# Leaky ReLU on ScalarE, mask and minimum in one VectorE step, head sums on VectorE from pair 2, and an unsplit last projection, in a four-layer graph attention kernel

**Profile.** How to read it: one execution, slowest core, us unless ns; L and a number is a source line. 1 busy time by engine, 2 the same in 40 slices (tenths; PEclk the granted TensorE clock), 3 DMA queues, 4 the chain that set the end, 5 groups by cost and what they waited for, 6 DMA issues and landing times. The chain is left out here.

```text
span 189.5 us, 5674 instructions; the slowest of 8 cores (187.1 to 189.5 us)
## 1 busy us (share of the span) xinstructions
PE 181.7 (96%) x1746; PEld 168.1 (89%) x1746; DVE 157.4 (83%) x675; ACT 139.1 (73%) x458; POOL 78.7 (42%) x90
## 2 busy tenths in 40 slices
...
GB/s 143 216 180 203 224 200 190 55 0 3 3 0 9 24 5 0 3 79 4 37 150 96 3 0 55 5 0 5 0 5 0 0 3 61 2 0 61 55 0 111
...
## 3 DMA queue, kind: packets, MB, share of 16 engines
...
## 5 line engine op out<-in xcount | busy, mean ns | idle before, releaser
L789 ACT ACTIVATE te_sb<-te_sb,nmax 128x128 f32<-128x128 f32 x128 | 45.2, 399 | 1.7 <-DVE nmax L1089 1.6
L1089 DVE CUSTOM_DVE_ANT_0 te_sb<-ps,pair_bias_sb 128x128 f32<-128x128 f32 x128 | 28.7, 285 | 1.4 <-PE ps L600 1.2
L733 ACT ACTIVATE e_sb<-leaky_sb,nmax 128x128 f32<-128x128 f32 x48 | 18.8, 395 | 8.8 <-DVE nmax L993 4.6
L1263 POOL TENSOR_TENSOR x<-o_sb,x 128x512 f32<-128x512 f32 (+1 forms) x9 | 10.5, 1166 | 34.2 <-DVE o_sb L1144 30.2
L719 ACT ACTIVATE xhi<-ps 128x512 fp32r<-128x512 f32 (+1 forms) x25 | 14.5, 581 | 8.9 <-PE ps L507 8.9
L611 PE MATMUL ps<-table,te_sb 128*128 128x128 f32 x128 | 18.2, 274 | 0.2 <-DVE o_sb L1144 0.2
L767 ACT ACTIVATE ptm_sb<-ps 128x512 f32<-128x512 f32 (+1 forms) x32 | 16.9, 568 | 1.7 <-PE ps L611 1.6
L921 DVE TENSOR_TENSOR xlo<-ps,xhi 128x512 fp32r<-128x512 f32 (+1 forms) x25 | 16.6, 663 | 1.8 <-ACT xhi L719 1.5
L576 PE MATMUL ps<-fp_sb,pt_sb 128*128 128x256 f32 x64 | 16.4, 387 | 0.3 <-ACT pt_sb L743 0.3
L507 PE MATMUL ps<-table,x 128*128 128x128 f32 x96 | 14.9, 276 | 0.9 <-POOL x L1263 0.8
L611 PEld LDWEIGHTS ps<-table,te_sb 128*128 128x128 f32 x128 | 14.5, 141 | 1.3 <-issue 0.7
(11 more groups left out here) (136 smaller groups left out, 558.5 us busy)
## 6 DMA issues: line engine op xcount, KB each, us to landing
...
```

What stands on the lines that cost most here:

```text
L733: last = act.activation(at(e[n], pair)[:, g, :], at(lk[n], pair)[:, g, :], ACT.Exp, scale=scale, bias=at(nmax[n], pair)[:, g:g + 1], accum ...
L789: last = act.activation(at(te2, pair)[:, j, c, g, :], at(te2, pair)[:, j, c, g, :], ACT.Exp, scale=-1.0, bias=at(nmax2, pair)[:, j, c, g:g ...
L1089: last = dve.tensor_tensor_reduce(at(te2, pair)[:, j, c, g, :], bank_of(f"sc{j}", whole(pair))[:, (c * G + g) * P:(c * G + g + 1) * P], at ...
```

**Old kernel.**

| | before |
|---|---|
| median of 3 runs | 190.86 us (190.67 to 214.48) |
| profiled execution, its own time | 191.25 us |
| span of the slowest core, of all cores | 189.5 us, 187.1 to 189.5 us |
| TensorE busy | 181.7 us (96%), 1746 matmuls |
| VectorE busy | 157.4 us (83%) |
| ScalarE busy | 139.1 us (73%) |
| GpSimd busy | 78.7 us (42%) |
| VectorE, one head sum (L1115) | 571 ns mean, 20 of them |
| ScalarE, reading out a sum in layer 2 (L789) | 198 ns mean, 64 of them |
| GpSimd, the last residual sum (L1263), one graph | 0.73 us, at 179.19 |
| VectorE, a sum of the same shape (L1144), one graph | 0.42 us, at 178.68 |
| TensorE, 4 matmuls of 128x256 of unsplit float32 (L576) | 1.10 us, at 183.29 |

**Task.**

```python
def _L0_gnn_ref(feats, adj_mat, fc_w, fc_b, q_w, q_b, k_w, k_b):   # layer 3 has the same form
    feat_proj = jnp.einsum('bnh,oh->bno', feats, fc_w) + fc_b
    q = jnp.einsum('bnh,oh->bno', feat_proj, q_w) + q_b
    k = jnp.einsum('bnh,oh->bno', feat_proj, k_w) + k_b
    logits = q + jnp.swapaxes(k, 2, 1)
    masked = logits + (1.0 - adj_mat) * NEG_INF
    masked = jnp.where(masked >= 0, masked, LEAKY_SLOPE * masked)
    atten = jax.nn.softmax(masked, axis=-1)
    return jnp.einsum('bnm,bmh->bnh', atten, feat_proj) + feats

def _L1_gnn_ref(node_fts, rel_edges, Wq, bq, Wk, bk, Wc, gamma, beta):
    ...   # one head, masked softmax, context projection, residual, layer norm

def _L2_gnn_ref(x, adjacency, W_q, b_q, W_k, b_k, W_v, b_v, w_g, b_g):
    ...
    scores = jnp.einsum('bihd,bjhd->bhij', Q, K) / jnp.sqrt(jnp.float32(hd))   # 8 heads
    a = x @ w_g[:D]
    c = x @ w_g[D:]
    scores = scores + (a[:, :, None] + c[:, None, :] + b_g + jnp.log(adjacency + EPS))[:, None, :, :]
    attn = jax.nn.softmax(scores, axis=-1)
    out = jnp.einsum('bhij,bjhd->bihd', attn, V).reshape(B, N, D)
    return out + x
```

**Patch.** In layers 0 and 3 VectorE now adds the mask to the key terms with the sign turned and takes the row's minimum in one instruction for each graph (`masked_columns`); two small steps on one number for each row give the negated maximum of the leaky logits (`least_logits`, `leaky_maximum`). The query term and the leaky ReLU become one ScalarE activation, Prelu, for each graph (`leaky_logits`, now on ScalarE). In layer 2 VectorE sums the exponentials from pair 2 on in place of pair 4. For the last pair, layer 3's transposed x is copied once and multiplied with the unsplit weight, so that the low part isn't made, and VectorE adds the residual in front of it in place of GpSimd. Buffers of layer 3's projection and input go from 1 to 2 and from 2 to 3. All five order lists and the table of PSUM banks are written anew; the adjacency of pair 0 is now the first transfer of SyncE's list. Nothing else of the arithmetic changes. The lists and the banks are left out below, but for two lines of the lists.

```diff
--- before.py
+++ after.py
@@ -40,14 +40,14 @@
 SCALARS = ("L0_gnn_q_b", "L0_gnn_k_b", "L3_gnn_b_q", "L3_gnn_b_k", "L2_gnn_b_g")
 Q_B0, _, B_Q3, _, B_G2 = range(len(SCALARS))
 DIRECT = 2
-SUMMED = 4
+SUMMED = 2
 LAST = 7
 WARM = 10
 
 RINGS = {
     "x0": 3, "xt0": 3, "adj0": 2, "neg0": 4, "neg1": 2,
     "xs0": 2, "xs1": 2, "xs2": 2, "xs3": 2,
-    "fp0": 2, "fp3": 1, "x1": 2, "x2": 3, "x3": 2, "y": 2,
+    "fp0": 2, "fp3": 2, "x1": 2, "x2": 3, "x3": 3, "y": 2,
     "qk": 2, "lk": 2, "e": 2, "pt": 2,
     "xt1": 1, "tt1": 1, "xc1": 2, "sum1": 1, "gam1": 1,
     "qt2": 1, "kt2": 1, "v2": 2, "bias2": 2, "log": 2, "te2": 2, "ptm2": 1, "ot2": 1, "o2": 2,
...
@@ -182,11 +185,11 @@
 
     "hi0 hi1 hi2 hi3 lo0 "
 
-    "qk0 qk3 row1 mask1 ac2 leaky0 leaky3 max0 max3 exp0 exp1 exp3 rinv0 rinv1 rinv3 "
+    "qk0 qk3 row1 mask1 ac2 least0 least3 leaky0 leaky3 max0 max3 exp0 exp1 exp3 rinv0 rinv1 rinv3 "
 
     "full1 flag1 stats1 mean1 veps1 rstd1 normal1 scaled1 x2_ready "
 
-    "log_adj exp2_0 exp2_1 exp2_2 exp2_3 sums2 rinv2 x3_ready "
+    "log_adj exp2_0 exp2_1 exp2_2 exp2_3 sums2 rinv2 x3_ready last_x3 "
 
     "neg0 neg1"
 ).split()
@@ -273,10 +276,12 @@
         lk = {n: ring(f"leaky_sb{n}", "lk", [G, P]) for n in (0, 1, 3)}
         nmax = {n: ring(f"nmax{n}", "small", [G]) for n in (0, 1, 3)}
         e = {n: ring(f"e_sb{n}", "e", [G, P]) for n in (0, 1, 3)}
+        ntop, least = ({n: ring(f"{name}{n}", "small", [G]) for n in (0, 3)} for name in ("ntop", "least"))
         rsum = {n: ring(f"rsum{n}", "small", [G]) for n in (0, 1, 3)}
         rinv = {n: ring(f"rinv_sb{n}", "small", [G]) for n in (0, 1, 3)}
         pt = {n: ring(f"pt_sb{n}", "pt", [G, P]) for n in (0, 1, 3)}
 
+        xt3 = sb("xt3_sb", [P, C, G, P])
         xt1, tt1 = ring("xt1_sb", "xt1", [C, G, P]), ring("tt1_sb", "tt1", [C, G, P])
         row1, xc1 = ring("row1_sb", "small", [G]), ring("xc1_sb", "xc1", [G, D])
         rflag1, veps1, rstd1 = (ring(f"{n}_sb", "small", [G]) for n in ("rflag1", "veps1", "rstd1"))
@@ -340,7 +345,8 @@
             before = used_before.get((name, pair, BANKS[name][pair] + part))
             if before:
                 ends_apart = before[0] in BEGINS["sc"] and before[1] == LAST
-                eng.wait_ge(drained[before[0]], before[1] + 1 + ends_apart)
+                left = s["hi3"] if before[0] == "xt3" and before[1] >= LAST else drained[before[0]]
+                eng.wait_ge(left, before[1] + 1 + ends_apart)
 
         def graphs(dram, pair):
             return dram[pair * G:(pair + 1) * G].rearrange("g n d -> n g d")
@@ -497,7 +503,10 @@
             def x_transposes(n, src, *src_done):
                 def emit(pair):
                     for done in src_done:
-                        ready(pe, done, pair)
+                        if n == 3 and pair >= LAST:
+                            ready(pe, s["last_x3"], pair - LAST)
+                        else:
+                            ready(pe, done, pair)
                     if n == 1 and pair == 0:
                         pe.wait_ge(s["table_loaded"], 16)
                     take_bank(pe, f"xt{n}", pair)
@@ -520,10 +529,17 @@
                             pe.wait_ge(*done)
                     if n == 0:
                         ready(pe, s["lo0"], pair - DIRECT)
+                    elif n == 3 and pair >= LAST:
+                        ready(pe, s["hi3"], pair)
                     else:
                         ready(pe, drained[f"xt{n}"], pair)
                     for part, g in enumerate(halves(n, pair)):
                         take_bank(pe, name, pair, part)
+                        if n == 3 and pair >= LAST:
+                            for c in range(C):
+                                last = pe.matmul(bank_of(name, pair, part)[:, 0:DX], xt3[:, c, g, :], wide[weight][:, c, :],
+                                                 start=(c == 0), stop=(c == C - 1))
+                            continue
                         last = split_products(bank_of(name, pair, part)[:, 0:DX],
                                               lambda a, c: at((xhi, xlo)[a][n], pair)[:, c, g, :],
                                               lambda b, c: (whi, wlo)[b][weight][:, c, :])
@@ -716,7 +732,8 @@
                     if pair - first >= RINGS[f"xs{n}"]:
                         for reader in last_reads:
                             read_out(act, reader, pair, f"xs{n}")
-                    act.activation(at(xhi[n], pair)[:, :, span(n, pair)], src, ACT.Copy).then_inc(hi_done, 1)
+                    to = xt3 if n == 3 and pair >= LAST else at(xhi[n], pair)
+                    act.activation(to[:, :, span(n, pair)], src, ACT.Copy).then_inc(hi_done, 1)
                 return emit
 
             def copy_context1(pair):
@@ -724,9 +741,23 @@
                 read_out(act, made["pv1"], pair, "xc1")
                 act.activation(at(xc1, pair), banks_of("xc1", pair)[:, :, 0:D], ACT.Copy).then_inc(drained["xc1"], 1)
 
+            def leaky_logits(n):
+
+                def emit(pair):
+                    ready(act, drained[f"kb{n}"], pair)
+                    ready(act, s[f"qk{n}"], pair)
+                    read_out(act, s[f"exp{n}"], pair, "lk")
+                    for g in halves(n, pair):
+                        last = act.activation(at(lk[n], pair)[:, g, :], at(lk[n], pair)[:, g, :], ACT.Prelu, scale=-1.0,
+                                              bias=at(qk[n], pair)[:, g, 0:1], alpha=SLOPE)
+                    last.then_inc(s[f"leaky{n}"], 1)
+                return emit
+
             def exponentials(n, max_done, exp_done, sums_read, scale):
                 def emit(pair):
                     ready(act, max_done, pair)
+                    if n in (0, 3):
+                        ready(act, s[f"leaky{n}"], pair)
                     read_out(act, made[f"pt{n}"], pair, "e")
                     read_out(act, sums_read, pair, "small")
                     for g in halves(n, pair):
@@ -804,7 +835,7 @@
                 "hi1": hi_part(1, s["hi1"], [made["xc1"], made["tt1"], s["full1"]]),
                 "hi2": hi_part(2, s["hi2"], [made["qt2"], made["kt2"], made["v2"]]),
                 "hi3": hi_part(3, s["hi3"], [made["p3"]]),
-                "xc1c": copy_context1,
+                "xc1c": copy_context1, "lk0": leaky_logits(0), "lk3": leaky_logits(3),
                 "exp0": exponentials(0, s["max0"], s["exp0"], s["rinv0"], 1.0),
                 "exp1": exponentials(1, drained["s1"], s["exp1"], s["rinv1"], -1.0),
                 "exp3": exponentials(3, s["max3"], s["exp3"], s["rinv3"], 1.0),
@@ -928,6 +959,8 @@
                     if pair == 0:
                         dve.wait_ge(drained["cst"], 1)
                     ready(dve, made[f"p{n}"], pair)
+                    read_out(dve, s[f"max{n}"], pair, "qk")
+                    read_out(dve, s[f"leaky{n}"], pair, "qk")
                     read_out(dve, drained[f"kb{n}"], pair, "qk")
                     gs = span(n, pair)
                     dve.tensor_tensor(at(qk[n], pair)[:, gs], banks_of(f"p{n}", pair)[:, :, D:DX], qk_const[n][:, gs], ALU.add)\
@@ -965,32 +998,40 @@
                 dve.tensor_tensor(at(ac2, pair), banks_of("v2", pair)[:, :, D:DX], gate_const2[:], ALU.add)\
                    .then_inc(s["ac2"], 1)
 
-            def masked_logits(n, qk_done, exp_done):
+            def masked_columns(n, least_done):
 
                 def emit(pair):
                     ready(dve, made[f"kb{n}"], pair)
+                    ready(dve, s["neg0"], whole(pair))
+                    read_out(dve, s[f"leaky{n}"], pair, "lk")
+                    read_out(dve, least_done, pair, "small")
+                    dve.nop(nofuse=True)
+                    for g in halves(n, pair):
+                        last = dve.tensor_tensor_reduce(
+                            at(lk[n], pair)[:, g, :], bank_of(f"kb{n}", pair)[:, g * P:(g + 1) * P], at(neg0, pair)[:, g, :],
+                            -1.0, HUGE, ALU.add, ALU.min, at(ntop[n], pair)[:, g:g + 1])
+                    last.then_inc(drained[f"kb{n}"], 1)
+                return emit
+
+            def least_logits(n, qk_done, least_done, max_done):
+
+                def emit(pair):
+                    ready(dve, drained[f"kb{n}"], pair)
                     ready(dve, qk_done, pair)
-                    ready(dve, s["neg0"], whole(pair))
-                    read_out(dve, exp_done, pair, "lk")
-                    for g in halves(n, pair):
-                        last = dve.scalar_tensor_tensor(out=at(lk[n], pair)[:, g, :],
-                                                        in0=bank_of(f"kb{n}", pair)[:, g * P:(g + 1) * P],
-                                                        scalar=at(qk[n], pair)[:, g, 0:1], in1=at(neg0, pair)[:, g, :],
-                                                        op0=ALU.add, op1=ALU.add)
-                    last.then_inc(drained[f"kb{n}"], 1)
-                return emit
-
```

(77 more changed lines are left out.)

66 lines of the change are left out of this document (31 added, 35 removed), and 60 rows, old and new, of the table BANKS.

**Outcome.** The edit cost 2.7% of the run time.

The changed kernel takes 195.84 us (194.63 to 196.77, 4 runs), the kernel before 190.76 us in the same comparison. The ratio is 1.0267, with a 95% interval of 1.0184 to 1.0351: slower by 2.7%, where 188.5 us had been forecast. Any of these kernels is some per cent slower in a few of its executions (214.48 us once for the kernel before); those are left out of all ratios, and of the times given for the experiments.

The account below looks back on a forecast made before the run. TensorE was taken to bound the kernel until about 178 us, then the last graph's dependent chain: 190.9 - 1.7 (chain) - 0.7 (allowance for waits and orders) = 188.5 us, 8 times in 10 between 186.2 and 191.2 us.

Parts of the forecast that it names:

- The 0.7 us: Whole kernel: 0.7 us allowed for the busier engines' waits and the new orders, subtracted in the sum.
- Two small VectorE steps: VectorE, passes through layers 0 and 3: two small steps estimated at 150 to 200 ns each.
- VectorE's saving: VectorE, layers 0 and 3: a pass goes from 1,577 ns to about 1,080 ns, some 8 us less over 17 passes.
- ScalarE's part: ScalarE: gains about 33 Prelus, at most 395 ns each, some 12 us; loses 32 read-outs of 198 ns, 6 us.
- head sums of pairs 2 and 3: VectorE: these added sums give back 8 x 571 ns = 4.6 us of its saving.
- TensorE bounds it, so little of this reaches the end: Until about 178 us TensorE is the limit; its matmuls hardly change in number, so other engines' changes barely move the end.
- The strongest way to the other side: From 60 to 160 us Prelu makes ScalarE the limit, cancelling the tail's gain: about 195 us; slower by over 2% had 0.05.
- The chain at the end: Last 10 us, dependent steps of the last graph: together some 1.7 us shorter.
- The unsplit product: Chain at the end: six products (0.98 us) become two unsplit ones, about 0.55 us, half of four that took 1.10 us.
- The low part: Chain at the end: this step goes, 0.43 us and 0.14 us to the next step.
- The residual on VectorE: Chain at the end: the residual sum on VectorE saves 0.3 us.
- Mask, leaky ReLU and maximum: Chain at the end: these steps together save about 0.25 us.

**Why the prediction was wrong.**

The forecast was 188.5 us, by 1.7 us gained in the chain at the end and 0.7 us in the body. Measured were 195.84 us against 190.76 us. The end gained nothing, and the body and start lost: the last graph's chain begins at 181.8 us in place of 177.7 (median of the 8 cores). The 0.7 us was called an allowance for busier engines' waits and new orders, which are costs, but the sum took it off the time; no run shows such a gain.

**The main cause.** Two small VectorE steps that the change brings in, each on two numbers for each row, often stand still until a running GpSimd instruction ends. They were priced as if they never waited. They have two SBUF operands each. Their medians are 160 and 152 ns, but they take up to 1,185 and 1,159 ns, and 11.9 us in all in place of 5.3 us. The exponentials wait for them, and TensorE for the exponentials: one such `nmax` step took 1.16 us, from 110.14 us to 20 ns after GpSimd's end, and TensorE had a hole of 1.2 us behind it. With the two steps replaced by reciprocals, which read one SBUF operand (the query term and the leaky ReLU are left out of the subtracted maximum), and all else of the change as it is, the kernel took 191.87 us, 1.0078 times the kernel before in place of 1.0267. This is 1.9 of the 2.7 points.

**The second, smaller cause.** The adjacency of pair 0 now goes ahead of the table. The table's first reader starts 0.8 us later (median of the 8 cores), and the first query and key terms come 0.4 us later. With the table first and the waits taken away, the kernel took 191.34 us, ratio 1.0034, against 191.87 us and 1.0078 with the waits alone taken away: 0.5 us. With the table first alone the ratio was 1.0145 in place of 1.0267. In both pairs the ratios' intervals just touch, so that this cause is less sure than the first.

**VectorE's saving, forecast as about 500 ns a pass and 8 us in all.** The three steps took 24.9 us in all before, and those that replace them 22.5 us: 2.4 us were saved. The sizes of the long steps were right (285 ns for the fused one, 82 ns for its read-out), and so was ScalarE's part (6 us more forecast, 6.7 us measured). The term that was mis-sized is that of the two small steps: estimated at 150 to 200 ns each, measured at 435 and 271 ns on average. This ate 6.6 us. With the head sums of pairs 2 and 3 added, VectorE's busy time is where it was, 157.4 and 157.2 us. The warning could be read before: the old leaky step, which reads two SBUF operands too, averaged 491 ns where its median was 415 ns and its longest 1,457 ns (source view, the kernel before).

```profile
L988 DVE SCALAR_TENSOR_TENSOR leaky_sb<-leaky_sb x17: 291/415/1457, 11.7 to 183.9; 128x256 f32<-128x256 f32 x15, 128x128 f32<-128x128 f32 x2
```

**"TensorE bounds it, so little of this reaches the end".** This was the wrong picture of the body. TensorE was "busy" for 96% of the span before and 95% after, yet 5 us were lost: the figure hides short waits, and the count of matmuls done by 160 us (1,510 before, 1,448 after, on the slowest core of each) shows them. The runs say that the other engines' waits and work reach the end, and that it depends on the order lists which do. In the old lists, the new leaky form alone took 1.0292 times the kernel before (197.25 us); without its Prelus on ScalarE 1.0047; without the small steps' waits 1.0305, which is no gain. In the new lists the small steps' waits cost 1.9 points with all Prelus in place, and with the old, longer VectorE form put back the ratio was 1.0571 (202.93 us), 3.0 points more than the change, though it took 10.0 us from ScalarE.

**The strongest way to the other side** was named with about the right time, 195 us, but with ScalarE's Prelus as its reason, and slower by over 2% had a chance of 0.05. That the time came so near is luck. As a reason it holds for the form alone in the old lists; the change had moved 32 read-outs of sums off ScalarE and laid its steps anew, and in it VectorE's waits were the larger cause. How much the Prelus still cost in the new lists wasn't measured. No table load for Prelu appeared: the changed kernel has one, of 1.28 us at its start, like the kernel before.

**The chain at the end, forecast as 1.7 us shorter.** It is as long as before. The timelines, from the last graph's `o_sb` to the last `y`, before:

```profile
178.68 0.42 DVE L1144 TENSOR_TENSOR o_sb<-ps,rinv_sb 128x256 f32<-128x256 f32 x1
...
182.65 0.32 PE L556 MATMUL ps<-table,qk_sb 128*128 128x128 f32 x1
...
184.55 0.40 ACT L733 ACTIVATE e_sb<-leaky_sb,nmax 128x128 f32<-128x128 f32 x1 [0.41 <-DVE nmax L993]
...
186.07 0.94 DVE L1036 SCALAR_TENSOR_TENSOR y<-ps,rinv_sb,x 128x256 f32<-128x256 f32 x2
```

and after:

```profile
182.79 0.42 DVE L1198 TENSOR_TENSOR o_sb<-ps,rinv_sb 128x256 f32<-128x256 f32 x1
...
183.25 0.42 DVE L1190 TENSOR_TENSOR x<-o_sb,x 128x256 f32<-128x256 f32 x1
...
184.12 0.69 ACT L751 ACTIVATE leaky_sb<-leaky_sb,qk_sb 128x128 f32<-128x128 f32 x2 [0.33 <-DVE ntop L1010]
...
184.29 1.99 PE L540 MATMUL ps<-w,xt_sb 128*128 128x258 f32 x8
184.72 0.36 ACT L736 ACTIVATE xt_sb<-ps 128x256 f32<-128x256 f32 x1
...
186.53 0.32 PE L572 MATMUL ps<-table,qk_sb 128*128 128x128 f32 x1
...
187.38 0.29 DVE L1010 CUSTOM_DVE_ANT_0 leaky_sb<-ps,neg_sb 128x128 f32<-128x128 f32 x1 [0.33 <-issue]
...
188.57 0.40 ACT L764 ACTIVATE e_sb<-leaky_sb,nmax 128x128 f32<-128x128 f32 x1
...
190.15 0.91 DVE L1080 SCALAR_TENSOR_TENSOR y<-ps,rinv_sb,x 128x256 f32<-128x256 f32 x2 [0.69 <-PE ps L592]
```

Before it is 178.68 to 187.01 us, 8.33 us; after it is 182.79 to 191.06 us, 8.27 us. The 8 cores agree: 8.30 to 8.33 us before, 8.27 to 8.29 us after. Four terms were taken for gains:

- The unsplit product. It was priced at half of four matmuls that took 1.10 us. But the profile shows each float32 product of this width as two matmuls, so those four were two products, not four. Two products of the unsplit form take 1.0 us (8 rows of 128x258 for both graphs in 1.99 us), the six of the split form took 0.98 us. The gain was nil.
- The low part, 0.43 and 0.14 us, is gone. But the copy that replaces the high part (0.36 us at 184.72) stands behind Prelus of the pair before (0.69 us at 184.12), so part of the gain went to a wait on ScalarE.
- The residual on VectorE takes 0.42 us where GpSimd took 0.73 us; the time from the end of `o_sb` to the transposes that read the sum stays at 0.87 us before and 0.86 us after, as TensorE was at other work when the sum was done.
- Mask, leaky ReLU and maximum. From the end of the key terms' spread to the start of the last exponential it is 182.97 to 184.55, 1.58 us, before, and 186.85 to 188.57, 1.72 us, after. The steps are shorter, but there are three in a row with another step of VectorE between them, and nothing was saved here. In other runs it depended on the lists: the new form alone in the kernel before made the whole chain 8.53 us in place of 8.33, and the old form put back into the changed kernel made it 8.74 us in place of 8.27.

**What stays open.** With waits and start taken away the kernel was at 1.0034 [1.0017, 1.0051]: the forecast gain isn't there in any run. Why the waits cost nothing in the old lists and 1.9 points in the new ones wasn't traced. Whether ScalarE's Prelus or the new lists hold it back in the new form wasn't tried.
